# Two-pass graph kernel: column order of the turned tiles, order of the second pass's turns, and place of ScalarE's first loads

### What is the reference?

```python
# adj: 5120 x 5120 f32, x: 5120 x 64 f32
e   = concat(user rows, item rows) each  p0*p1*(diag * ego @ W) + ego
h   = adj @ (adj.T @ e)                       # first pass over adj
x   = layernorm(x + layernorm_affine(h) + x)
u   = tanh(concat([x, t]) @ W1 + b1) @ W2 + b2
XB  = x @ B.T
x   = layernorm(x + u + adj @ XB - sum(adj, axis=1, keepdims=True) * XB)   # second pass over adj
```

### Which lines change?

Four things are altered. `turn_tiles` takes every fourth column of a block for each tile, and VectorE's turn of `VT` does the same, so one order of y serves both: `yT` and `y` lose their second version, with two copies on ScalarE and four products on TensorE a block. The turns of the second pass go buffer by buffer, both pieces of one before the next. ScalarE asks for its quarters of piece 0 ahead of the rounds and for those of pieces 1 to 4 after rounds 1, 4 and 8 in place of after all rounds. Six turns of the first group are done by VectorE at the end of rounds 10 and 11.

```diff
--- before.py
+++ after.py
@@ -86,8 +86,12 @@
 TPG = SETS // TJ
 TBUF = 3
 
-TURNS = [(h, 0) for h in range(TBUF)] + [(h, 1) for h in range(TBUF)] + [(h, c) for h in range(TBUF, TPG) for c in range(PIECES)]
+
+TURNS = [(h, c) for h in range(TPG) for c in range(PIECES)]
+EARLY = {NG: (0, 2), NG + 1: (2, PIECES * TBUF)}
 FIRST = 5
+
+FREE_AT = (0, 2, 5, 9, 9)
 TPQ = T // Q
 G2 = ROWS2 // P
 OC = D + 1
@@ -148,7 +152,7 @@
         b2c = sb("b2c", [P, D])
         csum = sb("csum", [P, 3])
         out_sel = sb("out_sel", [P, OC])
-        y = sb("y", [P, 2, CH, D])
+        y = sb("y", [P, CH, D])
 
         hid = sb("hid", [P, 2, ROWS2])
         w2z = sb("w2z", [H, D])
@@ -162,7 +166,7 @@
             AT = sb("AT", [P, NP, CH, G * P], scope=first)
             VT = sb("VT", [P, NV, CH, G * P], scope=first)
             E = sb("E", [P, T, D], scope=first)
-            yT = sb("yT", [P, 2, W], scope=first)
+            yT = sb("yT", [P, W], scope=first)
 
 
         xs = hT[:, 0:2 * G * D].rearrange("p (s t d) -> p s t d", s=2, d=D)
@@ -274,7 +278,7 @@
                 if n == 0:
                     eng.wait_ge(vt_made, HALVES * NV * NB)
                     eng.wait_ge(p1_done, 2 * NG * NB)
-                eng.wait_ge(p2_done, 2 * (NG * (NB - 1) + (0, 2, 5, 9, 9)[n]))
+                eng.wait_ge(p2_done, 2 * (NG * (NB - 1) + FREE_AT[n]))
 
         def sort_z(copy, q, b):
 
@@ -364,16 +368,12 @@
             def copy_yT(J):
 
                 act.wait_ge(p1_done, 2 * NG * J)
-                act.copy(yT[:, 0, :].rearrange("p (c w) -> p c w", c=2), ps[:, BANK_YT:BANK_YT + 2, 0:WC]).then_inc(yT_copied, 1)
-                by_quarter = yT[:, 1, :].rearrange("p (j q c) -> p q j c", q=Q, c=BLK)
-                for c in range(2):
-                    act.copy(by_quarter[:, 2 * c:2 * c + 2, :, :],
-                             ps[:, BANK_YT + c, 0:WC].rearrange("p (q j c) -> p q j c", q=2, c=BLK)).then_inc(yT_copied, 1)
+                act.copy(yT[:, :].rearrange("p (c w) -> p c w", c=2), ps[:, BANK_YT:BANK_YT + 2, 0:WC]).then_inc(yT_copied, 1)
 
             def copy_y(J):
 
                 act.wait_ge(y_turned, J)
-                act.copy(y[:, :, :, :], ps[:, BANK_Y, :].rearrange("p (v k d) -> p v k d", v=2, d=D)).then_inc(y_ready, 1)
+                act.copy(y[:, :, :], ps[:, BANK_Y, 0:CH * D].rearrange("p (k d) -> p k d", d=D)).then_inc(y_ready, 1)
 
             def keep_tiles(J, peeled):
                 if not peeled:
@@ -400,7 +400,12 @@
             copy_yT(NB)
             copy_y(NB)
 
-
+            def load_piece(n):
+                wait_slot(act, n)
+                for q in (2, 3):
+                    load_quarter(act, n, q, raw2_act[n])
+
+            load_piece(0)
             for i in range(ROUNDS):
                 if 3 <= i < NG + 3:
                     g = i - 3
@@ -431,13 +436,9 @@
                             act.wait_ge(z_copied, g + 1)
                             for b in range(Q if q < Q - 1 else Q // 2):
                                 sort_z(act.copy, q, b).then_inc(zm_act, 1)
-            def load_piece(n):
-                wait_slot(act, n)
-                for q in (2, 3):
-                    load_quarter(act, n, q, raw2_act[n])
-
-            for n in range(FIRST):
-                load_piece(n)
+                for n in range(1, FIRST):
+                    if FREE_AT[n] == i + 1:
+                        load_piece(n)
             def make_hid(m):
 
                 act.wait_ge(hid_mm, m + 1)
@@ -601,7 +602,7 @@
                 for h in range(HALVES):
                     u = HALVES * v + h
                     unit_in(dve, J, u)
-                    blocks = rawq[:, u % RQ, :, :].rearrange("p b (j c) -> p j b c", c=BLK)
+                    blocks = rawq[:, u % RQ, :, :].rearrange("p b (c j) -> p j b c", c=BLK)
                     rows = slice(h * RB1 * BLK, (h + 1) * RB1 * BLK)
                     dve.transpose(VT[:, v, :, rows].rearrange("p j (b r) -> p j b r", r=BLK), blocks).then_inc(vt_made, 1)
 
@@ -677,6 +678,25 @@
 
             wide = [P, G, D]
 
+
+            def piece_in(n):
+
+                if n < FIRST:
+                    dve.wait_ge(raw2_sp[n], 32)
+                    dve.wait_ge(raw2_act[n], 32)
+                else:
+                    dve.wait_ge(raw2_pool[slot_of(n)], 16 * Q * ((n - FIRST) // SLOTS + 1))
+
+            def turn_piece(m, h, c):
+
+                v, n = m * TPG + h, m * PIECES + c
+                if c == 0 and v >= TBUF:
+                    dve.wait_ge(tt_read, 2 * (v - TBUF + 1))
+                if h == 0:
+                    piece_in(n)
+                blocks = raw2[:, slot_of(n), :, h * TJ * BLK:(h + 1) * TJ * BLK].rearrange("p b (j c) -> p j b c", c=BLK)
+                rows = slice(c * PROWS, (c + 1) * PROWS)
+                dve.transpose(tt[:, v % TBUF, :, rows].rearrange("p j (b r) -> p j b r", r=BLK), blocks).then_inc(tt_made, 1)
 
             add_h(NB, 0)
             for i in range(ROUNDS):
@@ -716,29 +736,18 @@
                 if 1 <= i < NG + 1:
                     dve.wait_ge(sq2_made, i)
                     inner_sum(sqsum[:, 1, :], sq[:, 1, :, :]).then_inc(sq2_summed, 1)
-
-            def piece_in(n):
-
-                if n < FIRST:
-                    dve.wait_ge(raw2_sp[n], 32)
-                    dve.wait_ge(raw2_act[n], 32)
-                else:
-                    dve.wait_ge(raw2_pool[slot_of(n)], 16 * Q * ((n - FIRST) // SLOTS + 1))
+                if i in EARLY:
+                    if i == NG:
+                        dve.wait_ge(p2_done, 2 * NG * NB)
+                    for h, c in TURNS[slice(*EARLY[i])]:
+                        turn_piece(0, h, c)
 
             dve.wait_ge(z_copied, NG)
             for b in range(Q // 2, Q):
                 sort_z(dve.tensor_copy, Q - 1, b).then_inc(zm_dve, 1)
-            dve.wait_ge(p2_done, 2 * NG * NB)
             for m in range(NG2):
-                for h, c in TURNS:
-                    v, n = m * TPG + h, m * PIECES + c
-                    if c == 0 and v >= TBUF:
-                        dve.wait_ge(tt_read, 2 * (v - TBUF + 1))
-                    if h == 0:
-                        piece_in(n)
-                    blocks = raw2[:, slot_of(n), :, h * TJ * BLK:(h + 1) * TJ * BLK].rearrange("p b (j c) -> p j b c", c=BLK)
-                    rows = slice(c * PROWS, (c + 1) * PROWS)
-                    dve.transpose(tt[:, v % TBUF, :, rows].rearrange("p j (b r) -> p j b r", r=BLK), blocks).then_inc(tt_made, 1)
+                for h, c in TURNS[PIECES * TBUF if m == 0 else 0:]:
+                    turn_piece(m, h, c)
 
 
         @block.tensor
@@ -776,13 +785,14 @@
                 i = PGROUPS.index(g)
                 n = NP * J + i
                 raw_ready(J, g)
+
                 for u in range(2):
                     if not peeled or i:
                         pe.wait_ge(at_ready, 2 * n + u - 1)
                     for k in (2 * u, 2 * u + 1):
                         for r in range(G):
                             ins = pe.transpose(ps[:, BANK_T + k, r * P:(r + 1) * P],
-                                               raw[:, g % RAW, r, k * P:(k + 1) * P], ident[:, :])
+                                               raw[:, g % RAW, r, k:W:CH], ident[:, :])
                     ins.then_inc(t_done, 1)
 
             def raw_ready(J, g):
@@ -804,11 +814,10 @@
 
             def turn_y(J):
                 pe.wait_ge(at_ready, 2 * NP * J)
-                for v in range(2):
-                    pe.wait_ge(yT_copied, 3 * J + 2 * v - 2)
-                    for k in range(CH):
-                        ins = pe.matmul(ps[:, BANK_Y, (v * CH + k) * D:(v * CH + k + 1) * D], yT[:, v, k * P:(k + 1) * P],
-                                        add_halves[:, :], start=True, stop=True)
+                pe.wait_ge(yT_copied, J)
+                for k in range(CH):
+                    ins = pe.matmul(ps[:, BANK_Y, k * D:(k + 1) * D], yT[:, k:W:CH],
+                                    add_halves[:, :], start=True, stop=True)
                 ins.then_inc(y_turned, 1)
 
             def mm_h(J, g):
@@ -816,16 +825,16 @@
                 if g == 0:
                     pe.wait_ge(y_ready, J)
                 if g in PGROUPS:
-                    i, v, src = PGROUPS.index(g), 0, AT
+                    i, src = PGROUPS.index(g), AT
                     pe.wait_ge(at_ready, 2 * (NP * (J - 1) + i + 1))
                 else:
-                    i, v, src = VGROUPS.index(g), 1, VT
+                    i, src = VGROUPS.index(g), VT
                     pe.wait_ge(vt_made, HALVES * (NV * (J - 1) + i + 1))
                 pe.wait_ge(h_added, H_FREE + NG * (J - 1) + g - 1)
                 for c in range(2):
                     for k in range(CH):
                         half = k % 2 * D
-                        ins = pe.matmul(ps[half:half + D, BANK_P2 + g % 2, c * HN:(c + 1) * HN], y[:, v, k, :],
```

(1 more changed line is left out.)

### What did one profiled run look like?

One profiled execution on the slowest core, in us unless ns is written; L12 is line 12 of the kernel. 1 busy time (PEld: TensorE's weight loads), 2 busy tenths in 40 slices (PEclk: granted clock), 3 DMA queues, 4 the chain that ended last, 5 costly groups with the idle time before them and its releaser, 6 DMA issues.

```text
span 879.6 us, 16372 instructions
## 1 busy us (share of the span) xinstructions
PE 776.2 (88%) x6402; PEld 542.6 (62%) x6402; DVE 430.6 (49%) x491; ACT 207.0 (24%) x405; POOL 414.4 (47%) x642
## 2 busy tenths in 40 slices
PE   5889999999999999999999999537687887878785
PEld 4666777777777777777777767414465555646553
DVE  1233332333323332433323357355888888878882
ACT  1332222232222232322232325501011111111110
POOL 6765254543455353554445226304445546454532
PEclk9999999999999999999999999659799999979998
DMA  8999999999999999999999533159999999999970
GB/s 238 300 332 305 322 307 304 306 302 290 313 283 305 298 316 295 305 293 308 294 298 305 148 125 115 64 208 259 348 386 376 393 391 394 384 341 383 375 298 6
DMA packets 131542, 255.42 MB, mean 290 GB/s; under 512 B 49484, under 2 KB 49588, under 8 KB 131508
## 3 DMA queue, kind: packets, MB, share of 16 engines
q0 software_dynamic: 63680, 134.12, 47.9%
q1 hardware_dynamic: 66112, 114.22, 39.7%
q10 hardware_dynamic: 1716, 6.61, 2.2%
HBM read 253.21 MB, written 1.31 MB: 289 GB/s over the span
## 4 chain that ended last, share of the span: by engine, by line
PE 82%; DVE 8%; DMA 4%; ACT 2%; ACTq 1%; issue 1%; POOL 1%; SPq 0%; POOLq 0%; DVEq 0%
PE ps L944 20%; PE ps L799 20%; PE ps L828 20%; PE ps L784 13%; DVE tt L741 6%; DMA raw<-in_adj_dram 4%; PE ps L810 2%; PE ps L766 1%; PE ps L924 1%; ACTq L249 1%; PE ps L891 1%; ACT Zm L282 1%; PE ps L755 1%; PE ps L904 1%; ACT hT L362 1%
## 5 line engine op out<-in xcount | busy, mean ns | idle before, releaser
L261 POOL DMA_DIRECT2D rawq<-in_adj_dram x320 | 226.0, 714 | 228.7 <-DVE VT L606 222.3
L944 PE MATMUL ps<-tt,Zm 128*64 128x256 f32 x1600 | 210.0, 412 | 66.0 <-DVE tt L741 66.0
L741 DVE STREAM_TRANSPOSE tt<-raw 128x1280 f32<-128x1280 f32 x160 | 228.9, 1483 | 66.0 <-PE ps L944 49.5
L944 PEld LDWEIGHTS ps<-tt,Zm 128*64 128x64 f32 x1600 | 136.4, 148 | 125.6 <-issue 69.7
L799 PE MATMUL ps<-raw,E 128*64 128x256 f32 x1600 | 192.3, 385 | 0.0
L392 ACT COPY AT<-ps 128x1024 f32<-128x1024 f32 x120 | 115.6, 1015 | 287.2 <-PE ps L828 286.8
L799 PEld LDWEIGHTS ps<-raw,E 128*64 128x64 f32 x1600 | 114.7, 139 | 58.4 <-issue 3.2
L613 DVE TENSOR_TENSOR hT<-hT,ps 128x512 f32<-128x512 f32 x60 | 41.2, 687 | 182.0 <-PE ps L828 182.0
L784 PE MATMUL ps<-ident,raw 128*128 128x128 f32 x960 | 117.9, 276 | 0.0
L784 PEld LDWEIGHTS ps<-ident,raw 128*128 128x128 f32 x960 | 103.7, 141 | 21.2 <-issue 20.8
L828 PE MATMUL ps<-AT,y 128*64 128x256 f32 x960 | 116.8, 385 | 0.0
(11 more groups left out here) (84 smaller groups left out, 387.2 us busy)
## 6 DMA issues: line engine op xcount, KB each, us to landing
raw<-in_adj_dram SPq DMA_DIRECT2D x100, 1024.0 KB, 7.7
raw<-in_adj_dram POOLq DMA_DIRECT2D x140, 640.0 KB, 10.8
rawq<-in_adj_dram POOLq DMA_DIRECT2D x320, 128.0 KB, 5.6
raw<-in_adj_dram SPq DMA_DIRECT2D x10, 640.0 KB
raw<-in_adj_dram ACTq DMA_DIRECT2D x10, 640.0 KB
out_dram<-X SPq DMA_DIRECT2D x20, 64.0 KB, 5.3
X<-in_x_dram SPq DMA_DIRECT2D x1, 512.0 KB, 9.6
X<-in_x_dram SPq DMA_DIRECT2D x1, 384.0 KB, 8.0
```

The costliest lines, as they stand in the source:

```text
L261: eng.dma_start(rawq[q * BLK:(q + 1) * BLK, slot, :, :], src).then_inc(rawq_in[slot], 16)
L741: dve.transpose(tt[:, v % TBUF, :, rows].rearrange("p j (b r) -> p j b r", r=BLK), blocks).then_inc(tt_made, 1)
L944: ins = pe.matmul(acc(m)[half:half + D, :], Zm[:, k, :], tt[:, v % TBUF, i, :], start=(k < 2), stop=(k >= SETS - 2))
```

### What were the times without the change?

| | us |
|---|---|
| median of 3 runs | 889.01 |
| lowest, highest | 884.38, 890.05 |
| profiled execution: time | 881.32 |
| its span | 879.6 |
| PE busy in the span | 776.2 (88%) |
| DVE busy in the span | 430.6 (49%) |

### What was predicted before the run?

TensorE was taken to bound the first 557 us, late requests the passage, and TensorE's stops to slow later groups that transfers would then pace. 889 - 10 - 12 - 7 - 16 = 844 us; predicted 845, range 825 to 912.

### What happened to the run time?

The kernel now needs 2.8% less time.

| | before | after |
|---|---|---|
| median, us | 887.18 | 862.06 |
| lowest to highest, us | 884.38 to 890.05 | 860.81 to 863.54 |
| profiled span, us | 879.6 | 860.7 |

The ratio is 0.972, with a 95% interval of 0.968 to 0.976: 2.8% faster, inside the range given.

What follows compares the result with a forecast made beforehand.

Steps and rivals of the forecast that it cites:

- The start of the second pass: Passage between passes: ScalarE's issues and six first turns move into the rounds, so large products start near 574: 12 us won.
- the requests would lengthen the rounds by 3 us: Rounds before the second pass: eight ScalarE issues of about 0.75 us inside them lengthen them by 3 us.
- The order of the turns: Second pass: TensorE's stop goes, transfers take 13.2 us a group for 14.1; 0.9 us in 18 groups, 16 us.
- The first two groups: Start of the second pass: these took 33.7 us, 586.55 to 620.25, and need about 27: 7 us won.
- The turn of y: First pass: the products that turn y are halved, saving 1.0 us a block, 10 us in ten blocks.
- The transposes: First pass, 960 on TensorE: strided weight loads might add 80 to 90 ns each; no cost entered in the sum.
- the strongest case against: First pass: weight loads of words 16 bytes apart add about 80 us, time 925 us; slower by over 1% 0.27.
- TensorE's full stretch: First 557 us of the kernel: TensorE bounds it, with no idle time before its costly groups.
- the first term of the sum: First pass: 10 us won in ten blocks by halving the products that turn y.
- The other three terms: Passage and second pass: 12 us from an earlier start, 7 from the first two groups, 16 from 18 groups.

### Why was the prediction right on the time, and which steps were wrong?

**The main cause.** The kernel gained 25 us (887.2 to 862.1) because two gains of the second pass together outweigh a loss of 15 us in the first. With the column order put back, the kernel took 847.4 us where the kernel before took 884.4 beside it: ScalarE's early requests, the early turns and the new order of turns are worth 37 us together. With the column order alone it took 899.8 us, 15.4 more than before, because TensorE's strided weight loads made its 960 transposes 14.2 us longer (132.1 us for 117.9). The 22 us that 37 and 15 leave and the 25 of the first comparison differ by the kernel before, whose median was 887.2 there and 884.4 here.

**The start of the second pass: right.** It was forecast that the large products would begin 12 us sooner, near 574 us. With the old columns and the other parts of the change they begin at 573.5 us (before 586.6). In the kernel after, the passage from the last turn of y to them is 12.9 us shorter. The cause was the one named: ScalarE asked for its half of the first pieces behind its last copy. Moving the requests alone made the kernel 15.7 us faster (ratio 0.979, 0.972 to 0.986) and brought the large products 7.1 us nearer to the end of the first pass; the six early turns gave 6.1 more. It was forecast that the requests would lengthen the rounds by 3 us: it was 1.7 in the kernel after, and 3.5 with the requests alone.

**The order of the turns: right on the pace, wrong on what the stop costs.** It was forecast that TensorE's stop of 2.92 us in each group would go, that transfers would then set the pace, at 13.2 us a group for 14.1, and that 18 groups would give 16 us. With the order alone changed, VectorE's wait for TensorE disappeared, and its 60.2 us of idle time were all for transfers, which ran at 397 GB/s from 640 to 800 us for the 380 of before. TensorE and VectorE had passed three buffers to and fro; in the old order VectorE could not finish the first buffer of a group before it had begun the third, which was still being read. But the 14.1 us were a mean of two kinds of groups. Of 17 whole groups before, nine took 13.15 us at a granted clock of 0.97 to 1.00, no longer than the 13.4 us that the 17 groups took on average in the new order. The other eight took 14.5 to 16.1 us at 0.81 to 0.91. So the stop cost nothing at full clock. What cost time is that it closed a loop with no slack, in which all that a lower clock took from TensorE, 14.6 us over the eight groups, was added to the group. In the new order stretches at a clock of 0.88 kept 396 and 398 GB/s. The 17 groups got 9.2 us shorter with the order alone. Why the clock fell in some groups and not in others is open.

**The first two groups: twice the forecast.** Forecast were 7 us for the first two groups and 16 for the others, 23 in all; the second pass got 21.6 us shorter. That these agree is partly luck, as the parts do not. The profiles, with the output product of the second group as the first mark and that of the nineteenth as the second:

| us | first large product to first mark | to the second mark | to the end |
|---|---|---|---|
| before | 40.9 | 236.8 | 15.3 |
| order of turns alone | 38.4 | 227.6 | 15.4 |
| requests and early turns alone | 36.8 | 240.1 | 15.4 |
| all three, old columns | 27.0 | 229.4 | 15.4 |
| after | 27.5 | 228.4 | 15.5 |

All three parts together gained 13 to 14 us in the first two groups, where the order alone gained 2.5 and requests with early turns 4.1. So the two gains need each other, and only there. A likely reading, not tested by itself, is that the late first pieces are only fully felt once VectorE does not wait for TensorE. In the 17 groups behind, the order gave all of the gain; without it they even took 3.3 us more, with nine long groups where the kernel before had eight.

**The turn of y: wrong.** It was forecast that half the products meant half the time, 1.0 us saved a block and 10 us in all. The eight records that are left take 2.1 us a block, for the 2.0 us of sixteen. Each loads 128 words a partition which are four apart as its weights, and the busy time of such a load rose from 116 ns (18.6 us for 160) to 243 (19.4 us for 80). The saving was nil.

**The transposes: named as the risk, put at 0 in the sum.** The strided weight load was the strongest case against, at 80 to 90 ns for each of 960 transposes, 80 us. The cost is real but a sixth of that: 14.8 ns each, 14.2 us. A load's duration did rise by 70 ns, 141 to 211. But the loads are pipelined and their durations overlap: the busy time of a load went from 108 to 126 ns and the spacing of transposes from 123 to 138. Duration was no measure of throughput. VectorE's slower turns are not the cause: the loads took a median of 212 ns before the first of these turns had begun. The forecast also put the end of TensorE's full stretch at 557 us; in the trace before, the last product of the first pass starts at 546 us.

The step that failed is thus the first term of the sum: 10 us won in the first pass, where 15 were lost. The sum came to 844 us with that term; with 15 added in place of 10 taken it would have been 869, and the measured 862 lies between. The other three terms, 35 us together, measured 37 by the medians and 34 by the profiles, but not term by term: 13 us for the 12 of the start, 14 for the 7 of the first two groups, 7 for the 16 of the others. The forecast gain was 44 us and the measured one 25; the range of 825 to 912 held it because it left room for the strided loads.

The Trainium skill, "SBUF — State Buffer", Specifications, says that SBUF has lines of 16 bytes and wants at least two hits on each for full bandwidth. That the step of four (one hit a line) costs time agrees with the traces. But with a step of two, which has two hits a line, the weight load took 209 ns for 211 and the kernel 900.0 us for 899.8, so here the measurement decides against that rule. "Vector Engine (DVE) Microarchitecture Reference" of the Trainium skill, section 5.2, says of VectorE that a port streams at its full rate only in runs of two or more adjacent words, and puts a hop at every element at about 0.65 cycle, an estimated 0.68 ns at the 0.96 GHz of the same section. That fits better: VectorE's turn rose from a median of 1217 ns to 2050 for 1024 columns, 0.81 ns a column. Whether TensorE's loads follow the same rule no run here shows.

### What carries over to other kernels?

- Where two engines hand a small ring of buffers to and fro, finish the first buffer before any later one is begun. Work that touches all buffers first closes a loop without slack: here it took no longer than the transfers at full clock (13.15 us a group), but the 14.6 us that a lower clock cost TensorE in 17 groups were all added to it, and the transfers ran at 378 GB/s for 398.
- Transfers that stand behind an engine's last work in program order start only then. Put each request where its buffer comes free; ten requests ahead of and inside a chain of rounds lengthened it by 1.4 to 3.5 us, and with six early turns the passage was still 13 us shorter.
- A mean over groups can hide two kinds. Look at the groups one by one, with the granted clock of each, before a wait is given a price.
- A weight operand read with a step costs TensorE time, even at a step of two. Before a copy is saved by reading with a step, count who reads with the step: here 960 transposes paid 14 us so that 40 products and two copies a block could go, and the products that stayed doubled.

### What did the runs show of the hardware that was not expected?

- Weight loads of 128 words a partition, not side by side: 211 ns (step of 16 bytes) and 209 ns (8 bytes) for 141 in a transpose; a median of 329 ns for 192 in the products that turn y. Busy time of a load rose by a sixth in the transposes (108 to 126 ns) and doubled in the products (116 to 243). Why the two differ was not tried and stays open.
- VectorE's 32x32 turns over 128x1024 words, read four apart: a median of 2050 ns for 1217. It cost nothing that shows here: VectorE was busy 45 us of each 100 in the first pass, and TensorE had no idle time before its transposes.
- All 16 DMA engines together held 395 to 399 GB/s over 200 us of quarter pieces when they always had the next request; in the old order the same transfers ran at 378, with stretches of 5 us at 192 and 219 GB/s beside a group whose granted clock was 0.81 or 0.82.
